# Bias addition, x2 transfers and the ends of attention rearranged in a deformable-attention and recurrence kernel

### What is the reference?

```python
x = x + conv_ref(_ln_c(x))                     # deformable attention
t = _to_tokens(x)
t = t + ffn_ref(_ln_t(t), W, V, gamma, beta)   # recurrence
x = _from_tokens(t, x)

def conv_ref(x, ...):
    q = einsum(Wq, xc) + bq
    offset = tanh(einsum(Wc2, conv5x5(q, Wc1) + bc1)) * 5.0
    x_sampled = grid_sample_bilinear(xc, grid + offset)   # a gather
    k = einsum(Wk, x_sampled) + bk
    v = einsum(Wv, x_sampled) + bv + rel_bias
    attn = softmax(einsum(q, k) * SCALE)       # 256 heads, 64 x 64
    return (attn @ v) @ Wo.T + bo

def ffn_ref(x, W, V, gamma, beta):
    Wx = batch_norm(x @ W.T) * gamma + beta    # over all tokens
    yt = sigmoid(wx_t + yt @ V.T)              # one step after the other
    return all yt
```

### What was edited?

Units 0 to 3 begin at groups 0, 3, 6 and 9 of the second gather half, instead of 1, 4, 7 and 10. Unit 3 has its mix and residual in one step. The bn2 parts of h = 0 move one unit ahead, its variance, deviation and reciprocal move ahead as well, and unit 6's residual comes ahead of unit 7's normalise. Two places in the gather ring swap. x2 is stored unit by unit; h = 0 is read back in four parts between the stores of units 4 to 7. The output bias of h = 1 is added after the first seed of the recurrence, and no longer ahead of the memsets of the states' tiles.

```diff
@@ -21,7 +21,7 @@
 GA = 4
 NG = N // GA
 NU = 4
-FIRST_STEP = (1, 4, 7, 10)
+FIRST_STEP = (0, 3, 6, 9)
 RG = 5
 OFFSET_RANGE = 5.0
 SCALE = N ** -0.5
@@ -109,6 +109,7 @@
     steps += [("values", 0, n) for n in range(8)]
 
     parts = [("scores", "softmax"), ("exp0",), ("exp1",), ("normalise", "turn"), (), ("mix",), ("residual",)]
+    final = parts[:5] + [(), ("mix", "residual")]
     for i in range(NG + 4):
         if i < NG:
             rows("k", NG + i)
@@ -116,18 +117,18 @@
             flush()
         for u, first in enumerate(FIRST_STEP):
             if first <= i < first + len(parts):
-                steps += [(part, u) for part in parts[i - first]]
+                steps += [(part, u) for part in (final if u == NU - 1 else parts)[i - first]]
     u = NU
-    steps += [("scores", u), ("softmax", u), ("values", 1, 0), ("values", 1, 1), ("exp0", u),
+    steps += [("scores", u), ("softmax", u), ("values", 1, 0), ("values", 1, 1), ("bn2", 0, 0), ("exp0", u),
               ("values", 1, 2), ("values", 1, 3), ("exp1", u), ("scores", u + 1), ("softmax", u + 1),
-              ("values", 1, 4), ("values", 1, 5), ("bn2", 0, 0), ("normalise", u), ("exp0", u + 1),
-              ("turn", u), ("exp1", u + 1), ("scores", u + 2), ("softmax", u + 2), ("bn2", 0, 1),
+              ("values", 1, 4), ("values", 1, 5), ("bn2", 0, 1), ("normalise", u), ("exp0", u + 1),
+              ("turn", u), ("exp1", u + 1), ("scores", u + 2), ("softmax", u + 2), ("bn2", 0, 2),
               ("mix", u), ("values", 1, 6), ("values", 1, 7), ("normalise", u + 1), ("residual", u), ("exp0", u + 2),
-              ("turn", u + 1), ("exp1", u + 2), ("scores", u + 3), ("softmax", u + 3), ("bn2", 0, 2),
+              ("turn", u + 1), ("exp1", u + 2), ("scores", u + 3), ("softmax", u + 3), ("bn2", 0, 3),
               ("mix", u + 1), ("normalise", u + 2), ("residual", u + 1), ("exp0", u + 3),
-              ("turn", u + 2), ("exp1", u + 3), ("bn2", 0, 3), ("variance2", 0),
-              ("mix", u + 2), ("normalise", u + 3), ("residual", u + 2), ("turn", u + 3), ("deviation2", 0),
-              ("inverse2", 0), ("mix", u + 3), ("residual", u + 3)]
+              ("variance2", 0), ("turn", u + 2), ("exp1", u + 3), ("deviation2", 0),
+              ("mix", u + 2), ("residual", u + 2), ("normalise", u + 3), ("inverse2", 0), ("turn", u + 3),
+              ("mix", u + 3), ("residual", u + 3)]
     steps += [("bn2", 1, part) for part in range(4)] + [("variance2", 1)]
     for g in range(8):
         rows("n", g)
@@ -192,7 +193,7 @@
         PLACES = RG + more.shape[1]
 
 
-        SECOND_HALF = [7, 8, 0, 1, 2, 3, 4, 8, 0, 1, 2, 3, 4, 0, 1, 2]
+        SECOND_HALF = [7, 8, 0, 1, 2, 3, 8, 4, 0, 1, 2, 3, 4, 0, 1, 2]
 
         def place(g):
 
@@ -369,16 +370,25 @@
                         sp.dma_start(dst, src).then_inc(quads_out[h], 16)
 
 
-            for h in range(2):
-                sp.wait_ge(y_free, 4 * (h + 1))
+            def store_unit(u):
+                h, rows = u // NU, slice(16 * (u % NU), 16 * (u % NU) + 16)
+                sp.wait_ge(y_free, u + 1)
                 for s in range(2):
-                    sp.dma_start(x2_dram[2 * h + s].rearrange("a e f -> e a f"),
-                                 xr[N * s:N * s + N, h]).then_inc(x2_out[h], 16)
-                sp.wait_ge(x2_out[h], 32)
-                if h == 0:
-                    sp.wait_ge(q_free, q_use["k", 2 * NG - 1] + 1)
+                    sp.dma_start(x2_dram[2 * h + s, rows].rearrange("a e f -> e a f"),
+                                 xr[N * s:N * s + N, h, rows]).then_inc(x2_out[h], 16)
+
+            for u in range(NU):
+                store_unit(u)
+            sp.wait_ge(x2_out[0], 32 * NU)
+            sp.wait_ge(q_free, q_use["k", 2 * NG - 1] + 1)
+            for u in range(NU):
+                e = slice(16 * u, 16 * u + 16)
                 for s in range(2):
-                    sp.dma_start(x2n[h][N * s:N * s + N], x2_dram[2 * h + s]).then_inc(x2_in[h], 16)
+                    sp.dma_start(x2n[0][N * s:N * s + N, e], x2_dram[s, :, e]).then_inc(x2_in[0], 16)
+                store_unit(NU + u)
+            sp.wait_ge(x2_out[1], 32 * NU)
+            for s in range(2):
+                sp.dma_start(x2n[1][N * s:N * s + N], x2_dram[2 + s]).then_inc(x2_in[1], 16)
             sp.wait_ge(added[1], LEN)
             for s in range(2):
                 sp.dma_start(out[2 + s], x2n[1][N * s:N * s + N]).then_inc(stored, 16)
@@ -437,7 +447,7 @@
                         to[:, k].rearrange("p q f -> p (q f)"), None, quads[h].rearrange("(t c) f -> t (c f)", c=2),
                         bass.IndirectOffsetOnAxis(idx[:, h, a:a + 1], 1)).then_inc(gathered[n], 16)
             def output_bias(h):
-                pool.wait_ge(x2_in[h], 32)
+                pool.wait_ge(x2_in[h], (32 * NU, 32)[h])
                 nc.gpsimd.tensor_tensor(x2n[h], x2n[h], bor[:].unsqueeze(1).to_broadcast([P, N, N]),
                                         ALU.add).then_inc(bo_added, 1)
 
@@ -450,13 +460,14 @@
             pool.wait_ge(late_in, 16 * N_LATE)
             pool.wait_ge(ln2_ready, 4)
             output_bias(0)
-            output_bias(1)
             product_done(pool, 15)
             for n in range(2):
                 nc.gpsimd.memset(yb[n], 0.5).then_inc(yb_set, 1)
             pool.wait_ge(yb_set, 2)
             for n in range(2):
                 nc.gpsimd.memset(yb[n][:, :, :, N:], 0.0).then_inc(yb_set, 1)
+            pool.wait_ge(seeded[0], 1)
+            output_bias(1)
             pool.wait_ge(bo_added, 2)
             for q in range(LEN):
                 pool.wait_ge(y_done[1], BURN + q + 1)
```

### What does the profiler show before the change?

How to read it: one execution, slowest core, us unless ns; L and a number is a source line. 1 busy time by engine, 2 the same in 40 slices (tenths; PEclk the granted TensorE clock), 3 DMA queues, 4 the chain that set the end, 5 groups by cost and what they waited for, 6 DMA issues and landing times. The chain is left out here.

```text
span 393.5 us, 6467 instructions
## 1 busy us (share of the span) xinstructions
PE 232.6 (59%) x2330; PEld 192.4 (49%) x2330; DVE 279.0 (71%) x688; ACT 137.4 (35%) x464; POOL 195.2 (50%) x169
## 2 busy tenths in 40 slices
PE   0090896002978857497465566968367791999700
PEld 0080785002867757396354555857254351766400
DVE  0199762998788877546566769557779898788670
ACT  0111241000332221136361634298454680466500
POOL 1005060778777877777777774000009099008900
PEclk9999999555899996879895969898656996799955
DMA  9999980339933233333333332098406770000096
GB/s 135 179 288 156 210 204 15 94 107 265 301 110 95 83 106 102 101 105 96 106 95 102 101 105 71 11 159 170 94 3 118 149 162 0 2 1 0 2 195 232
DMA packets 59103, 45.56 MB, mean 116 GB/s; under 512 B 37504, under 2 KB 53760, under 8 KB 58560
## 3 DMA queue, kind: packets, MB, share of 16 engines
q1 hardware_dynamic: 50912, 28.04, 34.7%
q0 software_dynamic: 6144, 16.79, 14.3%
q10 hardware_dynamic: 2016, 0.33, 1.1%
HBM read 28.49 MB, written 16.65 MB: 115 GB/s over the span
## 5 line engine op out<-in xcount | busy, mean ns | idle before, releaser
L436 POOL DMA_INDIRECT ring<-quads,idx x92 | 96.0, 1044 | 40.6 <-issue 27.4
L523 ACT COPY xt<-ps_t 128x512 f32<-128x512 f32 (+1 forms) x80 | 40.3, 503 | 93.4 <-PE ps_t L911 84.9
L436 POOL DMA_INDIRECT xn<-quads,idx x36 | 38.0, 1055 | 11.0 <-issue 11.0
L911 PE MATMUL ps_t<-kc,xn 128*128 128x128 f32 x100 | 19.8, 301 | 34.6 <-DVE xn L669 20.8
L860 PE MATMUL ps_q<-kvw,xt 128*128 128x128 f32 x256 | 39.2, 304 | 0.0
L860 PE MATMUL ps_q<-comb,xt 128*128 128x228 f32 x128 | 33.4, 388 | 7.6 <-DVE vpr L684 7.5
L860 PEld LDWEIGHTS ps_q<-kvw,xt 128*128 128x128 f32 x256 | 36.7, 221 | 0.1
L448 POOL TENSOR_TENSOR qt<-xr,st 128x1024 f32<-128x1024 f32 x4 | 9.3, 2356 | 53.7 <-DVE st L643 53.7
L720 DVE TENSOR_TENSOR ring<-ring,wt 128x1024 f32<-128x1024 f32 x23 | 28.0, 1219 | 10.5 <-DMA ring<-quads,idx 10.5
L911 PEld LDWEIGHTS ps_t<-kc,xn 128*128 128x128 f32 x100 | 14.1, 155 | 37.5 <-DVE xn L669 20.9
L984 PE MATMUL ps_t<-kc,xn 128*128 128x128 f32 x64 | 14.5, 388 | 27.6 <-DVE xn L753 27.6
(11 more groups left out here) (196 smaller groups left out, 564.4 us busy)
## 6 DMA issues: line engine op xcount, KB each, us to landing
quads<-xn SPq DMA_DIRECT2D x12, 512.0 KB, 8.7
xr<-in_x SPq DMA_DIRECT2D x4, 1024.0 KB, 16.1
x_dram<-xr SPq DMA_DIRECT2D x4, 1024.0 KB, 11.7
vpr<-x_dram SPq DMA_DIRECT2D x4, 1024.0 KB, 10.0
vpr<-in_rel_bias SPq DMA_DIRECT2D x1, 2048.0 KB, 7.9
out<-vpr SPq DMA_DIRECT2D x2, 1024.0 KB, 9.0
out<-vpr SPq DMA_DIRECT2D x8, 256.0 KB, 5.1
quads<-xn SPq DMA_DIRECT2D x4, 480.0 KB, 5.6
```

Source lines behind the costliest of these rows:

```text
L436: nc.gpsimd.indirect_dma_start(to[:, k].rearrange("p q f -> p (q f)"), None, quads[h].rearrange("(t c) f -> t (c f)", c=2), bass.IndirectO ...
L523: nc.scalar.copy(xt[:, n % 2, 0:k].rearrange("p k c -> p (k c)"), ps_t[:, t % 2, 0:k * P]).then_inc(t_free, 1)
L911: ins = nc.tensor.transpose(o[:, P * k:P * k + P], row, ident)
```

### What were the times without the change?

| | before |
|---|---|
| median of three | 395.41 us |
| profiled execution, its time | 395.35 us |
| profiled execution, its span | 393.5 us |
| TensorE matmul busy | 232.6 us (59%) |
| VectorE busy | 279.0 us (71%) |
| ScalarE busy | 137.4 us (35%) |
| GpSimd busy | 195.2 us (50%) |
| mean granted TensorE clock | 0.828 of full speed |

### What did the forecast say?

Two stretches were taken to bound the kernel: batch statistics before the sigmoid steps, and the end of attention. 395.41 - 6.46 (bias addition) - 2.5 (all the rest) = 386.4 us, 8 in 10 between 382.8 and 389.6.

### Did it help?

Change in run time: -3.0%.

The changed kernel took 383.04 us (median of four runs, 381.48 to 384.63), against 395.34 us before (median of four, 393.69 to 395.83), a ratio of 0.9696 (95% interval 0.9635 to 0.9758). It is 12.3 us faster. The forecast was 386.4 us, with 8 in 10 between 382.8 and 389.6.

The account below looks back on a forecast made before the run.

Parts of the forecast that it names:

- The hold: Batch statistics before the sigmoid steps: VectorE's one-column subtraction ends with GpSimd's two bias additions; moving the second saves 6.46 us.
- The slower outcome that the forecast named: Whole kernel: the moved addition delays the seeds and spread transfers add a TensorE stall, giving 401.0 us; slower put at 0.04.
- held seeds: First sigmoid steps, slower case: the moved 8.9 us addition holds VectorE's seeds, costing 5.2 us after a three-step lead.
- a second stop of TensorE inside attention: Attention, slower case: the spread x2 transfers bring another TensorE stall of 6.88 us on the path.
- the 2.5 us for all the rest: Attention: earlier layer-norm steps, spread x2 transfers and units started a group earlier together save 2.5 us.
- one group's attention work: Last gather groups of the second half: starting units a group earlier clears about 1 us of attention work from them.
- TensorE's stop inside a mix: Attention, while x2 transfers ran: TensorE stood 6.88 us without visible releaser, VectorE lost 2.31; spread transfers may shorten it.

### Why was the prediction right, and where its terms were off?

**The main cause of the 12.3 us is the second output-bias addition on GpSimd.** Before, it ran while VectorE finished the batch statistics, and a subtraction of one column by another, which takes 0.16 us, took 6.62 us and ended with it. Moving that addition alone into the sigmoid steps (the recurrence), in the old kernel, brought 395.04 us down to 387.27. With it put back in the changed kernel that took 390.39 us instead of 383.04, 7.1 us more by the ratios to the kernel before (0.9875 against 0.9696).

**The hold was read rightly, its size too.** The forecast took 6.46 us off the chain. It had the 0.16 us from a product of two columns further on, and the subtraction itself took 0.16 us once nothing ran beside it. The way from the aggregation of the batch statistics on VectorE to the first seed, which starts the sigmoid steps, fell from 11.08 to 4.62 us, by 6.46. The rival reason, that the state tiles were cleared late behind the additions, was tried: with the tiles clear at 320.85 us and the addition right behind them, the subtraction took 6.91 us, ended with the addition to 0.02 us, and the kernel took 390.09 us. The first seed came at 332.75 us, 11.9 us behind the cleared tiles.

**The seeds were not held**, as the forecast said. They took 0.55 us with the 8.88 us addition beside them, and the later additions on GpSimd began 5.84 us behind its end. The slower outcome that the forecast named, 401.0 us, rested on held seeds and a second stop of TensorE inside attention, and neither came.

**The gain was under-forecast.** It was put at 9.0 us and came out at 12.3. By the stretches of the two traces 1.3 us of the difference lie in the sigmoid steps, which the forecast took as unchanged, and 2.0 us in the attention of both halves, for which it took 2.5 us and where the traces have 4.5.

**A gain was missed in the sigmoid steps.** With the addition moved alone they took 32.94 us instead of 34.57, and in the changed kernel 33.24. Their time follows the clock that TensorE was granted in their first 8 us, in all eight traces: 34.57 us at 0.76, 34.13 and 34.00 at 0.85 and 0.87, 33.24 at 0.96 and 0.97, 32.93 to 32.98 at 1.00. Whether the hold sets that clock is open. Ahead of the 0.76 TensorE had stood for 6.40 us on the held chain; but a held kernel with a stand of 6.96 us had 0.96, and the kernel with the old transfers, which was not held, 0.85. So 1.3 to 1.6 us is what these traces show, and no fixed price of the hold.

**The step that failed is the 2.5 us for all the rest, in its parts.** It was too small as a sum (the two stretches of attention, up to the last residual, gave 1.81 + 2.65 us), and counted one part that brought nothing:

- Starting units 0 to 3 a group earlier was put at about 1 us. From the issue of the last gather to the first scores of images 2 and 3 it took 9.50 us in the changed kernel and 12.42 us with the starts put back, so 2.9 us. To the first maximum of images 2 and 3, the start of their first softmax, it was 12.87 to 13.68 us in the three kernels with the old starts and 10.73 to 10.84 in the five with the new ones. The forecast named one group's attention work and did not follow TensorE's order: the turn of unit 3, which waits for VectorE's normalise, stood ahead of the rows of both last groups. The kernel gained less than that against the kernel before (1.81 us up to that maximum), as the last gather came 98.88 us behind the gather indices before and 100.02 us in the changed kernel. It was 98.88 to 100.09 us with the old starts and 100.02 to 100.99 with the new; two traces with one and the same code there differ by 0.9 us (98.88 and 99.80), so whether the earlier starts also slow the gather is open. With the starts put back the whole kernel took 384.95 us against 383.04, with overlapping intervals.
- Splitting and spreading the x2 transfers took away TensorE's stop inside a mix, 6.88 us. With whole transfers it came back with 5.29 us behind the same matmul, and attention of images 2 and 3 took 39.81 us instead of 38.33. The forecast had noted that VectorE lost 2.31 us to the stop; the whole gain of that stretch was 2.65 us, of which 1.48 came back with the old transfers. The whole kernel took 384.62 us so, 1.6 us more by the medians and 1.0 by the ratios, with overlapping intervals.
- The earlier variance, deviation and reciprocal of the second layer norm brought nothing to the time. With the old order of these steps the kernel took 383.50 us, within the 381.48 to 384.63 of the changed kernel, though TensorE again waited 2.49 us for the product rows. From the last residual to the aggregation both took the same, 30.56 and 30.54 us. The new order brought the second normalisation 0.9 us closer to the last residual (15.09 against 16.00 us). Then TensorE, done with the first half's rows sooner, had stood for 5.88 us instead of 2.74, was granted 0.57 of the full clock in the 8 us around its return instead of 0.79, and VectorE's 16 statistics took from 308.69 to 319.60 us, 10.9 us instead of 10.0, with waits for the copied products between them. That loss goes with the clock: in the changed kernel with the old transfers TensorE was granted 0.71, the statistics ran without a wait in 9.9 us, and the stretch from the last residual to the aggregation took 29.54 us, 1.0 less than in either of these two.

By the ratios the parts put back one at a time cost 7.1 us (addition), 1.9 (starts), 1.0 (transfers) and 0.3 (order), 10.2 us together, where the whole change has 12.0. The last three lie within the intervals, so their sizes rest on the traces and not on the times.

**What the stop inside the mix waited for** the forecast left open, and the traces show it. It sat behind one and the same matmul in four traces, and no engine ended it. The fourteenth of the 19 packets of 16 KB on the queue that the profile calls an instruction queue landed at 281.71 us in the kernel before, 5.4 us into the stop of 6.88, and TensorE went on at 283.18. In all four traces with a stop it went on 1.26 to 1.47 us behind the end of that packet, and in the four without one the packet had landed 1.50 to 1.74 us ahead of that matmul, in the changed kernel 1.51. The stops were long (6.88, 6.87 and 5.29 us) where the DMA engines' share in the 14 us from 262 to 276 us was 0.82 to 0.88, and 0.91 us or none at 0.09 to 0.28. The profile does not say what the packet waited for; that putting back the whole-half transfers alone brought back 5.29 us points at them.

The Trainium skill (Runtime: NRT & Kernel Launch, section "Instruction fetch mechanics") says that an engine's instructions are fetched in blocks through a DMA queue while the engine works, and that the cost is mostly hidden. The traces agree that such packets come while TensorE works (19 of 16 KB), but this one was not hidden: in the kernel before it cost TensorE 6.88 us, and VectorE 2.31.

### What carries over to other kernels?

A tiny VectorE operation with a time far above its twins' may be held by another engine, as the subtraction here was: compare its end with the ends of GpSimd's instructions, and move the long GpSimd instruction to where VectorE has no operation with two SBUF inputs on the path. Read the last groups of a loop for work of every engine that could have been done a group earlier. Before moving steps ahead in order to close a gap on TensorE, see which engine ends the stretch; if another one does, the gap only moves, and TensorE's clock may fall in it. Where an engine stops in the middle of a row of like instructions and no engine releases it, look at the packets of the instruction queue and at the large transfers beside them.

### What did the runs show of the hardware?

- A subtraction of 128x1 elements took 6.62, 5.57 and 6.91 us when a GpSimd addition was running, and ended within 0.03 us of it each time. The copy from PSUM (0.16 us) and the aggregation of the statistics (0.59 us) inside such additions were not held, nor were the seeds (0.55 us).
- In the 8 us around its return from 5.88 us of idle time TensorE was granted 0.57 of its full clock, around that from 2.74 us 0.79; these are means over its two levels of 1.2 and 2.4 GHz.
- A stop of TensorE without a releaser in the middle of a row of like matmuls came at the same instruction in four kernels, and ended 1.26 to 1.47 us behind one and the same packet of the instruction queue. It took 6.88, 6.87 and 5.29 us when the DMA engines' share had been 0.82 to 0.88, and 0.91 us or nothing at 0.09 to 0.28.
- The sigmoid steps, the same work each time, took 34.57 us where TensorE was granted 0.76 of its clock in their first 8 us, and 32.93 to 32.98 us where it was granted 1.00.
